# One pipelined block per bridge between the stages of a two-layer decoder

### What does this kernel compute?

```python
x = norm(resid * x + o @ Wo + bo)          # close the part before (resid is 2 after the first attention, else 1)
q = (x @ Wq + bq) / 4                      # open the next: q, k, v of self-attention from x,
k, v = src @ Wk + bk, src @ Wv + bv        # k and v of cross-attention from the context (src = ctx)
```

### What does the change do?

Each bridge becomes one block, `bridge`, that goes by four groups of four token tiles. The list `order` is walked by every engine: close group 0; then for each group close the next one, do a share of the work that does not depend on this bridge's result (k and v from the context), finish this group (root, normalise), turn it, project it to q, k, v, and in the second bridge look at four mask tiles. The two closing buffers hold two tiles each, the split's buffers are three instead of four, v's PSUM buffer one instead of two. Loads: a bridge issues its weights at its start (`early`) or, in the fifth and sixth, the attention before issues them; half of the mask is loaded in the first bridge, half in the second; the input comes in four parts. The bands of the relative bias and the cast of the constants are made on GpSimd (`aside`); `build_bands` and `mask_state` are gone, their work is inside `bridge`. The blank rows of the experts are set by GpSimd in the attention before. The bridge ahead of the first feed-forward part still stands ahead of `dequantise`.

```diff
+def bridge(nc, tag, x_tok, eye, fm, o_tok=None, hidden=None, w=None, bias=None, ones=None, resid=1.0, dst=None,
+           affine=None, jobs=(), v_job=None, scan=None, flag=None, arrive=None, ready=(), free_ready=(),
+           quarter=None, aside=None, early=(), eps=LN_EPS):
+    NB = T // BANK
+    TB = NT // NB
+    R = 3
...
+    order.append(("close", 0))
+    for g in range(NB):
+        if g + 1 < NB:
+            order.append(("close", g + 1))
+        interleave(free_work[g * len(free_work) // NB:(g + 1) * len(free_work) // NB],
+                   free_v[g * len(free_v) // NB:(g + 1) * len(free_v) // NB])
+        order += [("finish", g), ("turn", g)]
+        interleave([(j, f, g * BANK, (g + 1) * BANK, g) for j in jobs if j[1] is None for f in range(FT)],
+                   [(t, P, g) for t in range(TB * g, TB * (g + 1))] if v_follows else [])
+        if scan is not None:
+            order += [("scan", t) for t in range(TB * g, TB * (g + 1))]
...
+            def _(pe):
+                def close(g):
+                    if o_tok is not None:
+                        for pair in range(TB // 2):
+                            n = tp_use["close", g, pair]
+                            if n >= 2:
+                                pe.wait_ge(tp_kept, n - 1)
...
+                                    last = pe.transpose(tp[n % 2][:, (2 * f + j) * P:(2 * f + j + 1) * P],
+                                                        o_tok[:, TB * g + 2 * pair + j, f * P:(f + 1) * P], eye[:, :])
+                            last.then_inc(tp_done, 1)
+                    for pair in range(TB // 2 if KF else 0):
+                        y = TB // 2 * g + pair
...
+                        if y >= 2:
+                            pe.wait_ge(summed, y - 1)
...
+                        last.then_inc(y_done, 1)
+                def turn(g):
+                    pe.wait_ge(normed, TB * (g + 1))
...
+                def v_tile(n):
+                    t, rows, g = vtiles[n]
...
+                    if n >= 1:
+                        pe.wait_ge(vkept, n)
...
+            def _(dve):
+                def close(g):
+                    for pair in range(TB // 2):
+                        y = TB // 2 * g + pair
+                        if KF:
+                            dve.wait_ge(y_done, y + 1)
+                            dve.scalar_tensor_tensor(
+                                out=x_tok[:, 2 * y:2 * y + 2, :].rearrange("p t d -> p (t d)"),
+                                in0=x_tok[:, 2 * y:2 * y + 2, :].rearrange("p t d -> p (t d)"), scalar=resid,
+                                in1=yp[y % 2][:, :], op0=ALU.mult, op1=ALU.add).then_inc(summed, 1)
+                            dve.wait_ge(summed, y + 1)
...
+                        for t in (2 * y, 2 * y + 1):
+                            dve.bn_stats(stats[:, t, :], x_tok[:, t, :]).then_inc(counted, 1)
+                            dve.wait_ge(counted, t + 1)
+                            dve.bn_aggr(mean_var[:, t, :], stats[:, t, :]).then_inc(measured, 1)
+                def finish(g):
+                    at = slice(TB * g, TB * (g + 1))
+                    dve.wait_ge(measured, TB * (g + 1))
+                    dve.tensor_scalar(dev[:, at], mean_var[:, at, 1], eps, None, ALU.add).then_inc(shifted, 1)
+                    dve.wait_ge(rooted, g + 1)
+                    dve.reciprocal(rstd[:, at], dev[:, at]).then_inc(inverted, 1)
+                    dve.wait_ge(inverted, g + 1)
+                    for t in range(TB * g, TB * (g + 1)):
+                        dve.tensor_scalar(dst[:, t, :], x_tok[:, t, :], mean_var[:, t, 0:1], rstd[:, t:t + 1],
+                                          ALU.subtract, ALU.mult).then_inc(normed, 1)
...
+                for kind, n in order:
+                    if kind == "close":
+                        close(n)
+                    elif kind == "finish":
+                        finish(n)
+                    elif kind == "work":
+                        subtract(n)
+                    elif kind == "v":
+                        v_out(n)
+                    elif kind == "scan":
+                        look_at(n)
...
+            def _(sp):
+                if aside is not None:
+                    aside[0](sp)
+                for to, what, sem in early:
+                    sp.dma_start(to, what, allow_slow_non_contiguous=True).then_inc(sem, 16)
+                if aside is not None:
+                    aside[2](sp)
+                for n, (j, f, lo, hi, _) in enumerate(work):
+                    sp.wait_ge(third, n + 1)
...
 def attention(nc, tag, nk, mode, q_dram, k_dram, v_sb, o_tok, ident, flip=None, bands=None,
...
                 load_row(0, 0)
                 load_max(2, 0)
+                if blank is not None:
+                    sp.wait_ge(blank_set, 1)
+                for to, what, sem in early:
+                    sp.dma_start(to, what, allow_slow_non_contiguous=True).then_inc(sem, 16)
...
-                close("a0c", a["L0_attn_WoT"], None, 2.0, fetch_operands)
...
-                to_feature_major(nc, "x0t", x_tok, fm, eye)
-                project_split(nc, "x0s", [(w[0], fm, T, 0.25, cols[0], q_dram, False),
-                                          (w[1], ctx, TC, 1.0, cols[1], kx_dram, True)], (w[2], ctx, TC, vb, v_sb),
-                              scan=(mask_sb, mask_in, largest))
-                mask_state(nc, "x0f", largest, flag)
+                    bridge(nc, "x0", x_tok, eye, fm_spare, o_tok=o_tok, w=w[0], resid=2.0,
+                           jobs=[(w[1], None, T, 0.25, bqk[:, 0, :], q_dram, False),
+                                 (w[2], ctx, TC, 1.0, bqk[:, 1, :], kx_dram, True)],
+                           v_job=(w[3], ctx, TC, vb, v_sb),
+                           scan=lambda t: (mask_of(t), mask_in[t // 4], 16), flag=flag,
+                           ready=[(w_in, 16 * len(loads))], free_ready=[(ctx_in, 16)], quarter=bqk[:, 0, :],
+                           early=loads + [(ctx[:, :, :], in_major(a["ctx_t"]), ctx_in)]
+                           + [(mask_hi[:, 4 * n - 8:4 * n - 4, :], mask_rows[:, 4 * n:4 * n + 4, :], mask_in[n])
+                              for n in (2, 3)])
```

More of the change, by code:

```diff
@@ L69, in sem, with cols_at, interleave @@
         return self.sems[-1]
-def to_feature_major(nc, tag, x_tok, x_fm, ident, scale=None, shift=None):
+def cols_at(src, k, lo, hi):
+    if len(src.shape) == 4:
+        return src[:, k, lo // BANK, lo % BANK:lo % BANK + hi - lo]
+    return src[:, k, lo:hi]
+def bridge(nc, tag, x_tok, eye, fm, o_tok=None, hidden=None, w=None, bias=None, ones=None, resid=1.0, dst=None,
[4 more added lines that the diff above has]
+    R = 3
+    dst = x_tok if dst is None else dst
+    KF = FT if o_tok is not None else 0 if hidden is None else hidden.shape[1]
+    work, vtiles, order, tp_use = [], [], [], {}
+    def interleave(some_work, some_v):
+        for n in range(max(len(some_work), len(some_v))):
+            if n < len(some_work):
+                order.append(("work", len(work)))
+                work.append(some_work[n])
+            if n < len(some_v):
+                order.append(("v", len(vtiles)))
+                vtiles.append(some_v[n])
+    free_work = [(j, f, lo, hi, None) for j in jobs if j[1] is not None for f in range(FT) for lo, hi in cols_of(j[2])]
+    free_v, v_follows = [], False
+    if v_job is not None:
+        v_follows = v_job[1] is None
+        if not v_follows:
+            free_v = [(n, min(P, v_job[2] - n * P), None) for n in range(-(-v_job[2] // P))]
+    order.append(("close", 0))
[9 more added lines that the diff above has]
+            order += [("scan", t) for t in range(TB * g, TB * (g + 1))]
+    for kind, g in order:
+        if kind == "close" and o_tok is not None:
+            for pair in range(TB // 2):
+                tp_use[kind, g, pair] = len(tp_use)
+        if kind == "turn":
+            for f in range(FT):
+                tp_use[kind, g, f] = len(tp_use)
@@ new lines, in bridge @@
+        stats = m.sb("stats", [P, NT, 6])
+        mean_var = m.sb("mean_var", [P, NT, 2])
+        dev = m.sb("dev", [P, NT])
+        rstd = m.sb("rstd", [P, NT])
+        if work:
+            whole = [m.sb(f"whole{b}", [P, BANK]) for b in range(2)]
+            rest = [m.sb(f"rest{b}", [P, BANK]) for b in range(R)]
+            parts = [m.sb(f"parts{b}", [P, PARTS, BANK], BF16) for b in range(R)]
+        if scan is not None:
+            largest = m.sb("largest", [P, NT])
+            own, every = m.sb("own", [P, 1]), m.sb("every", [P, 1])
@@ new lines, in bridge @@
+        tp_done, tp_kept, y_done, summed, counted, measured, shifted, rooted, inverted, normed = (
+            m.sem(n) for n in ("tp_done", "tp_kept", "y_done", "summed", "counted", "measured", "shifted", "rooted",
+                               "inverted", "normed"))
+        done, cast, resid_in, second, third, vdone, vkept, scaled = (
```

(261 more changed lines are left out.)

278 lines of the change are left out of this document (125 added, 153 removed).

### What does the profiler show before the change?

The page is one execution under the profiler, slowest core; times in us unless marked ns, Lnnn a source line. Parts: engine busy times, 40 slices in busy tenths (PEclk is TensorE's granted clock), DMA queues, the critical chain, the costliest instruction groups (busy, mean ns, idle before and its releaser), DMA issues. The chain is left out here.

```text
span 3517.7 us, 57893 instructions
## 1 busy us (share of the span) xinstructions
PE 2888.5 (82%) x17054; PEld 1260.0 (36%) x17054; DVE 2266.0 (64%) x4537; ACT 1826.3 (52%) x3514; POOL 251.9 (7%) x505
## 2 busy tenths in 40 slices
PE   4799999669999999573569999976389999997591
PEld 2244444332333332331433444433223333333471
DVE  3777676178888885537548777726688888863112
ACT  3266566334777777246134666642427777773110
POOL 1000000020000000003120000000200000000103
PEclk9699999877999999786778999998669999998696
DMA  2322222431111110000032222110111111100341
GB/s 90 87 57 66 59 50 55 164 106 33 33 41 40 32 48 10 31 0 0 0 110 54 56 54 54 45 34 0 64 41 49 33 32 48 32 25 28 108 151 51
DMA packets 119754, 182.13 MB, mean 52 GB/s; under 512 B 32264, under 2 KB 89148, under 8 KB 119632
## 3 DMA queue, kind: packets, MB, share of 16 engines
q1 hardware_dynamic: 115920, 174.30, 17.6%
q0 software_dynamic: 1536, 4.20, 0.4%
q10 hardware_dynamic: 2176, 2.10, 0.2%
HBM read 147.45 MB, written 32.24 MB: 51 GB/s over the span
## 5 line engine op out<-in xcount | busy, mean ns | idle before, releaser
L644 ACT ACTIVATE x1a_probs<-x1a_scores 128x512 f32<-128x512 f32 (+1 forms) x832 | 424.7, 617 | 230.7 <-PE x1a_scores L529 230.6
L644 ACT ACTIVATE x0a_probs<-x0a_scores 128x512 f32<-128x512 f32 (+1 forms) x832 | 437.8, 599 | 197.2 <-PE x0a_scores L529 196.9
L692 DVE TENSOR_REDUCE x1a_max_part<-x1a_ring 128x1 f32<-128x512 f32 x768 | 477.0, 683 | 89.5 <-PE x1a_ring L516 84.9
L692 DVE TENSOR_REDUCE x0a_max_part<-x0a_ring 128x1 f32<-128x512 f32 x768 | 482.5, 684 | 73.7 <-PE x0a_ring L516 70.9
L644 ACT ACTIVATE a0a_probs<-a0a_scores 128x512 f32<-128x512 f32 (+3 forms) x640 | 305.7, 541 | 242.4 <-PE a0a_scores L536 176.3
L644 ACT ACTIVATE a1a_probs<-a1a_scores 128x512 f32<-128x512 f32 (+3 forms) x640 | 297.3, 542 | 196.8 <-PE a1a_scores L529 110.0
L516 PE MATMUL x1a_ring<-x1a_k_max,x1a_q_max 97*128 97x512 bf16 (+1 forms) x1024 | 323.2, 351 | 34.6 <-DMA x1a_k_max<-kx_parts 34.0
L516 PE MATMUL x0a_ring<-x0a_k_max,x0a_q_max 96*128 96x512 bf16 (+1 forms) x1024 | 322.8, 351 | 24.0 <-DMA x0a_k_max<-kx_parts 23.4
L529 PE MATMUL x1a_scores<-x1a_q_exp,x1a_k_exp 100*128 100x512 bf16 (+1 forms) x832 | 313.8, 385 | 21.1 <-ACT x1a_probs L644 9.1
L529 PE MATMUL x0a_scores<-x0a_q_exp,x0a_k_exp 99*128 99x512 bf16 (+1 forms) x832 | 310.2, 384 | 9.1 <-DMA x0a_q_exp<-x0a_max_row 4.6
L692 DVE TENSOR_REDUCE a0a_max_part<-a0a_ring 128x1 f32<-128x512 f32 (+3 forms) x384 | 212.3, 585 | 55.1 <-PE a0a_ring L516 53.6
(11 more groups left out here) (376 smaller groups left out, 3747.7 us busy)
## 6 DMA issues: line engine op xcount, KB each, us to landing
e1x_w<-in_L_ffn_W_dram SPq DMA_DIRECT2D x16, 1024.0 KB, 8.3
x_mask<-in_mask_1x1xSxS_ff_dram SPq DMA_DIRECT2D x4, 3202.0 KB, 22.5
q_parts<-a0s_parts SPq DMA_DIRECT2D x24, 128.0 KB, 1.8
k_parts<-a0s_parts SPq DMA_DIRECT2D x24, 128.0 KB, 1.8
a0a_q_max<-q_parts SPq DMA_DIRECT2D x16, 192.0 KB, 2.9
a0a_q_max<-q_parts SPq DMA_DIRECT2D x48, 64.0 KB, 2.7
a0a_k_max<-k_parts SPq DMA_DIRECT2D x16, 192.0 KB, 3.1
a0a_k_max<-k_parts SPq DMA_DIRECT2D x48, 64.0 KB, 2.9
```

Of the source, the lines that this page charges most:

```text
L644: act.activation(probs[(b * NG + g) % 2][kt - kts[0]][0:rows, lo:hi], scores[score_bank(n, b)][0:rows, lo - base:hi - base], ACT.Exp).then ...
L692: dve.tensor_reduce(max_part[:, at, c:c + 1], bank[:, 0:w], op=ALU.max, axis=AX.X).then_inc(emptied, 1)
```

### What were the times without the change?

| what | value |
|---|---|
| time, median of 3 runs | 3515.43 us (3513.88 to 3515.76) |
| profiled execution, its own time | 3519.64 us |
| its span in the profile | 3517.7 us |
| TensorE busy | 2888.5 us (82%) |
| VectorE busy | 2266.0 us (64%) |
| ScalarE busy | 1826.3 us (52%) |
| GpSimd busy | 251.9 us (7%) |
| granted TensorE clock, mean | 0.899 |

### What was predicted before the run?

Between the attentions the kernel was taken as bound by the order of its blocks, not by an engine. The terms -52 + 30 + 15 = -7 us gave about 3508 us, range 3472 to 3534.

### What happened to the run time?

The edit cost 1.8% of the run time.

The changed kernel takes 3577.24 us (median of four runs, 3574.39 to 3579.3) beside 3515.49 for the kernel before: a ratio of 1.0176, 95% interval 1.0163 to 1.0189. It is slower by 62 us, 1.8%.

A forecast was written before the change was run, and what follows sets the result against it.

The forecast's parts named there:

- early loads: Loads issued ahead of bridges save 15 us at the start, 16 in the second, 11 in the fifth, 10 in the last: 52.
- the price of the pipelining: Walking each bridge by groups costs 30 us net in TensorE idle time and 15 us in the second bridge's mask work.
- the gaps: TensorE idles 6 us per group, four times in six bridges: 144 us, against some 114 in the old order; 30 net.
- the looks at the mask: In the second bridge four now stand in a row ahead of the next close instead of under the split: 15 us lost.
- The strongest way to the other side: Idle time of 7 us per group instead of 6 costs 24 us more, giving 3532 us; slower overall had chance 0.34.

### Why was the prediction wrong?

The main cause of the 62 us is the place of one step in the list that all engines walk. The finish of a group (root, normalise) stands behind the close of the next group and directly ahead of its own turn, so TensorE waited 23 times for normalised tiles, 89.5 us in all, and ran at half clock behind such gaps. With the finish alone moved one group ahead the kernel took 3483 us for 3577, 95 less. With the four groups put back into one serial order, all else kept, it took 3475, 102 less and 42 below the kernel before (3517). So the early loads and the single block gave back some 42 us, and the pipelining in this order cost 102. By the profiled executions 62 of these 102 are idle time of TensorE, and in 39 it is busy longer with the same matmuls.

The step that failed is the price of the pipelining: forecast as 45 us (30 for the gaps, 15 for the looks at the mask), measured as 102. The clock of TensorE behind a gap was put at nothing, and that is 39 us.

- Early loads, predicted as 52 us saved: right in size. With the groups in serial order, but the loads early and one block per bridge, the profiled execution was shorter than that of the kernel before by 20.3 us in the first bridge, 16.6 in the second, 4.8 in the fifth and 12.8 in the last: 54.5 in all, predicted as 15, 16, 11 and 10. The stretch from the third bridge to the fourth was 12.2 us longer, all of it busy time of TensorE, which leaves the 42. No run had the loads alone, without the new block. In the changed kernel the first transposes came 31 us earlier at the start, and the waits ahead of the second and fifth bridge fell from 24.9 to 9.8 and from 12.6 to 1.1 us. One new wait came with them: in the fourth bridge TensorE waits for the q, k, v weights before the closing products that don't need them, and starts 6 us after its input (VectorE's last piece ends at 1745.77, the first matmul starts at 1752.00; before 1714.57 and 1714.89). No run undid it.
- The gaps, predicted as 6 us per group, 144 us, less 114 us of idle time in the old serial order: 30 us net. The mechanism was as forecast, VectorE's finish behind the close of the next group. Both sizes were too high: the gaps came to 89.5 us, and the old order's waits of TensorE before its turns to some 60 (14.9 us in the first bridge behind its loads, 0.7 in the third, and these four):

```profile
PE a1t_ps L91 <- PEq L1578: 15.6, 1, 15.6
PE x1t_ps L91 <- PEq L1578: 10.7, 1, 10.7
PE x0t_ps L91 <- PEq L1578: 9.5, 1, 9.5
...
PE e1t_ps L91 <- PEq L1479: 8.8, 1, 8.8
```

  That the difference is again some 30 us is luck: two errors that cancel.
- The clock, in no term of the forecast. Behind a gap of 3.9 us TensorE's granted clock was 0.50, 1.2 instead of 2.4 GHz: eight transposes took 1.97 us for 1.12, four matmuls of 512 columns 3.78 for 1.88. Filling the same wait with transposes of the identity gave back 39 us, with the order untouched. The trace of the kernel before had a sign of it: a granted clock of 0.55 in the 25.3 us of the second bridge with four matmuls, beside 0.96 in a full split stage. The Trainium skill, "TensorE: Matmul & The Clock Gate", section "Why this matters for your kernels", advises to leave no long idle gaps between bursts of matmuls, because the clock falls to half in them. By that rule each group starts slow, and the trace agrees behind these gaps (1.97 for 1.12 us).
- The looks at the mask, predicted as 15 us lost: right. Moved into the time in which VectorE waits for the turn and the first cast, they gave 18 us back.
- These parts, 30 of net waits, 39 of clock and 18 of looks, make 87 of the 102 us; they overlap in part, and the rest is not attributed.
- The strongest way to the other side named the right term, a gap of 7 us for 6, and still came to only 3532 us, because it stretched the wait and not the work behind it. The range ended at 3534.

### What carries over to other kernels?

A software pipeline in which every engine walks one list only overlaps if each step's input was finished a step earlier; put the normalise of a group ahead of the work of the group before it, not ahead of its own use. A gap of 4 us on TensorE cost more than 4 us here: look at the matmuls behind it at half speed, and compare busy time at equal instruction counts to see it. The gain came from the early loads and the single block, not from the groups: with the finish moved ahead the pipeline took 3483 us (3470 to 3495), and the same block in serial order 3475 (3463 to 3477).

### What did the runs show of the hardware that was not expected?

The half clock can last while TensorE is working. With the groups put back into serial order, TensorE was busy 32.64 of 33 us in the third bridge and its granted clock was 0.50 throughout; then it rose (first two lines: length, the five engines, granted clock, DMA share, GB/s). In the changed kernel the fifth bridge shows it too, over 12 us without a break (last line):

```profile
1389.00:1422.00 33.00, 32.64 (x77) 19.27 (x77) 7.17 (x20) 3.58 (x6) 0.00 (x0) 0.50 0.21 71
1422.00:1450.00 28.00, 21.03 (x85) 14.09 (x84) 13.69 (x44) 7.04 (x14) 0.00 (x0) 0.81 0.00 1
...
2391.00:2403.00 12.00, 12.00 (x23) 6.67 (x24) 1.79 (x5) 0.43 (x1) 0.00 (x0) 0.50 0.00 0
```

So not every half clock here stands behind a gap of 3.9 us. The kernel with the finish moved ahead, the one with TensorE kept busy and the one with the looks at the mask moved had the same 0.50 in the third bridge, while the changed kernel itself had 0.84 over the same work. What decides it was not tried. It may be why these kernels vary by up to 25 us from run to run, where the kernel before varies by 5: with the finish moved ahead the mean granted clock was 0.892 in the slowest run (3495 us) and 0.901 in the fastest (3470). That is argued and not shown.
